# A decoder layer on one core: the last stage in two parts with four row buffers, and later transposes of three weight matrices

**Profile.** How to read it: one execution, slowest core, us unless ns; L and a number is a source line. 1 busy time by engine, 2 the same in 40 slices (tenths; PEclk the granted TensorE clock), 3 DMA queues, 4 the chain that set the end, 5 groups by cost and what they waited for, 6 DMA issues and landing times.

```text
span 808.1 us, 14421 instructions
## 1 busy us (share of the span) xinstructions
PE 726.1 (90%) x4404; PEld 557.4 (69%) x4405; DVE 507.7 (63%) x1349; ACT 301.2 (37%) x599; POOL 221.8 (27%) x280
## 2 busy tenths in 40 slices
PE   4769989999999999999988746999999999999994
PEld 3646656677666776656654534888888888888883
DVE  3777886666866677566776542466566666656663
ACT  3514455525545246443466411222222222222220
POOL 0504333326333362343422240011111111111111
PEclk9959999999999999999999986999999999999999
DMA  8568453304543044420457110101010110110100
GB/s 244 154 183 222 118 132 79 80 0 132 152 108 78 0 131 128 133 57 21 131 134 254 56 66 13 27 24 38 15 37 26 39 39 26 39 39 26 38 27 3
DMA packets 41332, 65.69 MB, mean 81 GB/s; under 512 B 11207, under 2 KB 13255, under 8 KB 41296
## 3 DMA queue, kind: packets, MB, share of 16 engines
q1 hardware_dynamic: 36768, 56.85, 26.4%
q0 software_dynamic: 2800, 8.43, 2.8%
q10 hardware_dynamic: 1728, 0.01, 0.1%
HBM read 26.43 MB, written 14.46 MB: 51 GB/s over the span
## 4 chain that ended last, share of the span: by engine, by line
PE 74%; DVE 9%; issue 6%; POOL 4%; ACT 3%; DMA 3%; SPq 0%; POOLq 0%; DVEq 0%; ACTq 0%
PE A L459 12%; PE A L460 11%; PE A L461 11%; PE B L678 4%; PE num L564 4%; PE B L529 4%; PE C L551 4%; PE den L564 3%; PE num L459 2%; PE num L461 2%; PE num L460 2%; POOL rope L932 2%; PE C L461 2%; PE C L459 2%; PE C L460 2%
## 5 line engine op out<-in xcount | busy, mean ns | idle before, releaser
L459 PE MATMUL A<-arena 128*128 128x512 f32 (+2 forms) x472 | 179.6, 380 | 7.8 <-DVE arena L1301 2.9
L460 PE MATMUL A<-arena 128*128 128x512 f32 (+2 forms) x472 | 173.8, 368 | 0.0
L461 PE MATMUL A<-arena 128*128 128x512 f32 (+2 forms) x472 | 173.6, 368 | 0.0
L1077 DVE CUSTOM_DVE_ANT_0 B<-B,cst 128x128 f32<-128x128 f32 (+3 forms) x256 | 122.8, 509 | 79.4 <-PE B L529 74.8
L459 PEld LDWEIGHTS A<-arena 128*128 128x128 f32 x472 | 91.7, 194 | 28.3 <-issue 7.5
L1301 DVE TENSOR_TENSOR arena<-B,arena 128x512 fp32r<-128x512 f32 x77 | 53.0, 688 | 80.0 <-ACT arena L882 80.0
L796 ACT ACTIVATE probsA<-C 128x512 f32<-128x512 f32 (+1 forms) x128 | 62.6, 494 | 105.0 <-PE C L551 104.4
L461 PEld LDWEIGHTS A<-arena 128*128 128x128 f32 x472 | 90.9, 193 | 14.8
L460 PEld LDWEIGHTS A<-arena 128*128 128x128 f32 x472 | 91.6, 194 | 12.3
L551 PE MATMUL C<-arena 128*128 128x256 f32 (+2 forms) x256 | 91.0, 364 | 5.9 <-ACT probsB L796 3.0
L529 PE MATMUL B<-arena 96*128 96x256 f32 (+2 forms) x256 | 82.0, 365 | 14.9 <-DVE mx L1077 9.7
(11 more groups left out here) (154 smaller groups left out, 1321.7 us busy)
## 6 DMA issues: line engine op xcount, KB each, us to landing
arena<-rope SPq DMA_DIRECT2D x192, 128.0 KB, 2.5
probsB<-sorted_rows SPq DMA_DIRECT2D x20, 256.5 KB, 2.6
sorted_rows<-ybuf SPq DMA_DIRECT2D x20, 256.0 KB, 4.0
x_in<-in_x_dram SPq DMA_DIRECT2D x4, 1024.0 KB, 6.6
rows<-in_x_dram SPq DMA_DIRECT2D x4, 1024.0 KB, 7.4
x_in<-in_ctx_dram SPq DMA_DIRECT2D x2, 1024.0 KB, 8.0
rope<-in_ctx_dram SPq DMA_DIRECT2D x2, 1024.0 KB, 8.3
probsA<-in_L_attn_w_qkv_dram SPq DMA_DIRECT2D x2, 768.0 KB, 8.1
```

Source lines behind the costliest of these rows:

```text
L459: pe.matmul(o, l_hi, r_hi, start=first, stop=False)
L460: pe.matmul(o, l_hi, r_lo, start=False, stop=False)
L461: return pe.matmul(o, l_lo, r_hi, start=False, stop=last)
L1077: a = dve.tensor_tensor_reduce(scores, scores, mask[:, S - w:S], 1.0, -3.0e38, ALU.add, ALU.max, mx[:, qt, h:h + 1])
```

**Old kernel.**

| | before |
|---|---|
| time, median of 3 runs | 808.42 us |
| the profiled execution's own time | 810.1 us |
| its span in the trace | 808.1 us |
| TensorE busy | 726.1 us (90%) |
| VectorE busy | 507.7 us (63%) |
| ScalarE busy | 301.2 us (37%) |
| GpSimd busy | 221.8 us (27%) |
| granted TensorE clock, mean | 0.962 |
| chain that ended last | PE 74%; DVE 9%; issue 6%; POOL 4%; ACT 3%; DMA 3% |

**Computes.**

```python
x = _layernorm(x + _L0_attn_ref(x, w_qkv, b_qkv, w_o, b_o))      # causal attention with rotary q, k
x = _layernorm(x + _L0_xattn_ref(x, itok, ctx, ctx, ctx))        # experts by token id, 4 matrices
x = _layernorm(x + _L0_ffn_ref(x, W_up, W_down, W_gate, W_expert))

# expert part: expert e = min(tid // 6250, 3); Wg = Wu = Wd = ctx[e]
g = silu(x @ ctx[e].T); u = x @ ctx[e].T; y = (g * u) @ ctx[e].T

# feed-forward part
logits = x @ W_gate.T                                            # 8 gates
rw = softmax(top_k(logits, 2))
shared = relu(x @ W_up.T) @ W_down.T
out = shared + sum(rw) * (x @ W_expert)
```

**Change tried.** The last stage becomes two loops one after the other. The first does z and y for the 19 sorted tiles, normalizes, and scatters each x2 row to a new DRAM tensor at the token's place in an order by expert without padding (`cpos`, computed beside `pos` and carried as one more column of each row; padding rows fall outside the bound and are dropped). The second loads 16 full tiles from there, does u, e and d, and scatters the output. Rows of the first part are loaded into four buffers, and the residual is read from them directly; ScalarE's copy is gone. silu·z is now sigmoid (ScalarE) times square (ScalarE), one VectorE multiplication instead of two. The transposes of ctx[3], W_up and W_down (LATE, twelve groups of four) are issued behind the last output projection; `prep_unit` keeps those of ctx[0] to ctx[2]. The low parts of W_expert are made by VectorE inside the first slots of the first loop.

```diff
+    x2_rows = nc.dram_tensor("x2_rows", [NTOK, D + 1], F32).ap()
...
+        EARLY = (E - 1) * KT
+        LATE = 3 * KT
...
-        A_LAST = "qkv" + "p" * ((E + 1) * KT) + "oooo"
+        A_LAST = "qkv" + "p" * EARLY + "oooo"
...
-            if isinstance(s, int) and s == STEPS - 1 and u < 3 * KT:
+            if isinstance(s, int) and s == STEPS - 1 and u < KT:
                 return (2 * KT + u,)
...
+            for c in range(2):
+                sp.dma_start(sorted_rows.rearrange("(t p) r -> p t r", p=P)[:, :, D + c:D + c + 1],
...
+            def load_x2(t):
+                j, k = number(t, 2), place_in(t, 2)
+                if later(j - 1):
+                    hold(sp, sp_passed, e_read, j - 1)
+                hold(sp, sp_passed, x2_scattered, 16 * (j + E))
...
+            for tt in range(TT):
+                out_project(NB - 1, tt)
             pe.wait_ge(b_read, nB_score(STEPS - 1, JM - 1) + 1)
             pe.wait_ge(c_read, nC_score(STEPS - 1, J - 1) + 1)
-            pe.wait_ge(raw_loaded[E + 1], 16)
-            for k in range(KT):
-                transposed((ringB + ringC)[k], E + 1, k).then_inc(down_done, 1)
-            for tt in range(TT):
-                out_project(NB - 1, tt)
+            for n in range(LATE):
+                m, k = EARLY // KT + n // KT, n % KT
+                if k == 0:
+                    pe.wait_ge(raw_loaded[m], 16)
+                if n >= 4:
+                    pe.wait_ge(prep_lo, n - 3)
+                transposed((ringB + ringC)[n % 4], m, k).then_inc(late_done, 1)
...
+            def x_slot(r, m):
+                z_part((r, m))
+                x1_transposes((r, m + 1))
+                y_part((r, m - 1))
+                gu_transposes((r, m))
+
+            def f_slot(r, m):
+                e_part((r, m), 0)
+                hid_transposes((r, m))
+                e_part((r, m), 1)
+                x2_transposes((r, m + 1))
+                d_part((r, m))
+                u_part((r, m + 1))
+
+            pe.wait_ge(a_read, DVE_LOOP + DVE_BATCH * (NB - 1) + 2 + EARLY + TT)
+            pe.wait_ge(prep_lo, LATE)
+            x1_transposes((0, 0))
+            z_part((0, 0))
+            x1_transposes((0, 1))
+            gu_transposes((0, 0))
+            with pe.Fori(0, SORTED // 4) as r:
+                for m in range(1, 5):
+                    x_slot(r, m)
...
-            with pe.Fori(1, SORTED) as i:
-                e = expert_of(i)
-                pe.wait_ge(x2_ready, i)
-                tile_transposes(4 * i - 1, 1, x2)
-                z_part(i, e, 4 * i - 2)
-                u_part(i - 1, 4 * i - 1)
-                pe.wait_ge(gu_done, i + 1)
-                tile_transposes(4 * i, 0, gu)
-                e_part(i - 1, 0)
-                pe.wait_ge(relu_done, i)
-                tile_transposes(4 * i + 1, 1, hid)
-                y_part(i, e, 4 * i)
-                pe.wait_ge(x1_loaded, 16 * i + 32)
-                tile_transposes(4 * i + 2, 0, x1_in)
-                e_part(i - 1, 1)
-                d_part(i - 1, 4 * i + 1)
...
 # ScalarE
                 act.activation(silu, ringA[0][:], ACT.Sigmoid).then_inc(sig_done, 1)
+                act.activation(sq, ringA[0][:], ACT.Square).then_inc(z_read, 1)
...
 # GpSimd
+            def x2_out_rows(t):
+                i, k = number(t, 4), place_in(t, 2)
+                if later(i):
+                    pool.wait_ge(x2_scattered, 16 * i)
+                hold(pool, pool_passed, x2_ready, i + 1)
+                pool.indirect_dma_start(x2_rows, bass.IndirectOffsetOnAxis(ap=place_ring[:, k:k + 1], axis=0), x2_out[k], None,
+                                        bounds_check=NTOK - 1, oob_is_err=False).then_inc(x2_scattered, 16)
...
 # VectorE
             scale_row(last, TT - 1, last + TT)
+            for n in range(LATE):
+                hi, lo = late_parts(n)
+                dve.wait_ge(prep_hi, EARLY + n + 1)
+                dve.tensor_tensor(lo, (ringB + ringC)[n % 4][:], hi.bitcast(F32), ALU.subtract).then_inc(prep_lo, 1)
...
+            def gated(t):
+                i = number(t, 4)
+                dve.wait_ge(z_read, i + 1)
+                dve.tensor_tensor(gu, silu, sq, ALU.mult).then_inc(gu_done, 1)
...
+            def x_slot(r, m, scale):
+                i = number((r, m), 4)
+                gated((r, m))
+                x_tile_lo(i + 1, x1T_hi, x1T_lo)
+                if scale:
+                    second_scale((r, m - 2))
+                g_tile_lo(i, guT_hi, guT_lo)
+                if not isinstance(i, int) or i > 0:
+                    second_sum((r, m - 1))
```

More of the change, by code:

```diff
@@ L176, in decoder_layer @@
         sort = sb("sort", [P, 24, NTILE])
-        gu, x2, silu, hid = rope[:, 0, 0, 0, :], rope[:, 0, 0, 1, :], rope[:, 0, 1, 0, :], rope[:, 0, 1, 1, :]
+        gu, sq, silu, hid = rope[:, 0, 0, 0, :], rope[:, 0, 0, 1, :], rope[:, 0, 1, 0, :], rope[:, 0, 1, 1, :]
+        x1_ring = [rows[:, k, 0:D + 2] for k in range(4)]
+        vv_flat = vv[:].rearrange("p a t d -> p (a t d)")
+        x2_out = [vv_flat[:, k * (D + 1):(k + 1) * (D + 1)] for k in range(2)]
+        obuf = vv_flat[:, 2 * (D + 1):2 * (D + 1) + D]
         probsB_flat = probsB[:].rearrange("p h s -> p (h s)")
-        x1_in = probsB_flat[:, 0:ROW]
-        x1_res = probsB_flat[:, ROW:2 * ROW]
+        x2_ring = [probsB_flat[:, k * (D + 1):(k + 1) * (D + 1)] for k in range(2)]
         acc = rden[:]
-        obuf = vv[:, 0, 0:2, :].rearrange("p t d -> p (t d)")
         lg = sb("lg", [P, GATES])
@@ L292, in at_out @@
         def at_out(b, tt):
-            return (3 + (E + 1) * KT if isinstance(b, int) and b == NB - 1 else A_BATCH - 1 - TT) + tt
+            return (3 + EARLY if isinstance(b, int) and b == NB - 1 else A_BATCH - 1 - TT) + tt
         def at_prep(n):
@@ L363, in max_units, with number, place_in, turn @@
             return [m for m in range(JM) if MAX_UNIT[m] == u]
+        def number(t, ring):
+            return ring * t[0] + t[1]
+        def place_in(t, ring):
+            return t[1] % ring
+        def turn(t, ring):
+            return t[0] + t[1] // ring
+        def later(value):
+            return not isinstance(value, int) or value > 0
         block = stack.enter_context(nc.Block())
@@ L443, in _, with load_x1 @@
             sp.wait_ge(scattered, 16 * NTILE)
[L444 to L452, removed]
+            def load_x1(t):
+                i, k = number(t, 4), place_in(t, 4)
+                if later(i - 3):
+                    hold(sp, sp_passed, x1_free, i - 3)
+                src = sorted_v[i, :, 0:D + 2] if isinstance(i, int) else sorted_4[bass.ds(t[0], 1), t[1], :, 0:D + 2].rearrange("o p r -> (o p) r")
+                sp.dma_start(x1_ring[k], src).then_inc(x1_loaded[k], 16)
+            def load_x2(t):
[3 more added lines that the diff above has]
+                hold(sp, sp_passed, x2_scattered, 16 * (j + E))
+                src = x2_v[j, :, :] if isinstance(j, int) else x2_2[bass.ds(t[0], 1), t[1], :, :].rearrange("o p r -> (o p) r")
+                sp.dma_start(x2_ring[k], src).then_inc(x2_loaded[k], 16)
+            for i in range(4):
+                load_x1((0, i))
+            with sp.Fori(1, SORTED // 4) as r:
+                for m in range(4):
+                    load_x1((r, m))
+            for i in range(SORTED - 3, SORTED):
+                load_x1((0, i))
+            for j in range(2):
+                load_x2((0, j))
+            with sp.Fori(1, NTILE // 2) as r:
+                for m in range(2):
+                    load_x2((r, m))
+            sp.wait_ge(out_stored, 16 * NTILE)
         @block.tensor
@@ L671, in _, with expert_of @@
             z_bank, u_bank, y_bank, d_bank = ringA[0], ringA[1], num, den
[L673 to L682, removed]
+            def expert_of(t):
+                return pe.value_load(tile_expert[0:1, bass.ds(number(t, 4), 1)], min_val=0, max_val=E - 1)
             def times(o, l_hi, l_lo, rhs):
@@ L690, in selected, with x1_transposes @@
                 return lambda k: (ctx_hi[:, e, k, :], ctx_lo[:, e, k, :])
[L692 to L695, removed]
-                times(z_bank[:], x1T_hi, x1T_lo, selected(e)).then_inc(z_done, 1)
-            def y_part(i, e, n):
-                pe.wait_ge(t_read, n + 1)
-                if not isinstance(i, int):
+            def x1_transposes(t):
+                i, k = number(t, 4), place_in(t, 4)
+                pe.wait_ge(x1_loaded[k], 16 * turn(t, 4) + 16)
+                if later(i):
+                    pe.wait_ge(xt_read, i)
+                for k4 in range(KT):
+                    mm = pe.transpose(ringB[0][:, k4 * P:(k4 + 1) * P], x1_ring[k][:, k4 * P:(k4 + 1) * P], ident)
+                mm.then_inc(xt_done, 1)
@@ new lines, in gu_transposes, with z_part @@
+            def gu_transposes(t):
+                i = number(t, 4)
+                pe.wait_ge(gu_done, i + 1)
+                if later(i):
+                    pe.wait_ge(gt_read, i)
```

(222 more changed lines are left out.)

242 lines of the change are left out of this document (110 added, 132 removed).

**Predicted.** The prediction took TensorE to bound the last stage and to stay the bound. Its terms summed to 27.7 + 9 + 4.5 + 3 - 3.5 = 40.7 us less, for a forecast of 768 us, range 760 to 783.

**Effect.** Faster: a run takes 4.3% less time than it did.

The changed kernel takes 773.98 us (median of 4 runs, 769.37 to 776.54) against 807.96 us (four executions of the kernel before): a ratio of 0.9567, 95% interval 0.9516 to 0.9618.

What follows compares the result with a forecast made beforehand.

Steps and rivals of the forecast that it cites:

- Main cause: Last stage, second part (u, e, d): run for 16 tiles instead of 19, 3 x 9.2 = 27.7 us less.
- The start of the stage: Start of the last stage: slots overlap from the second tile on, two short waits of about 2 us remain; 9 us less.
- The end of the stage: End of the last stage: no wait for its last x2, low part made ahead of the gated sums; 3 us less.
- The last attention step: Last attention step: loses eight groups of transposes of about 0.6 us from its 19 us; 4.5 us less.
- The late low parts: Gap before the last stage: twelve low parts on VectorE, 0.69 us each, pass its end by about 1 us.
- the added small operations of the sort: In the sort: the added small operations cost 2.5 us.
- The rival: First loop: slots paced by chained scatters, 8.7 us instead of 6.4, 44 us more, 812 us; chance of slower 0.03.

**Why the prediction was right, and what it mis-sized.**

The forecast was 768 us, 40.4 us less than before; the changed kernel takes 774 us, 34 us less. Most of the gain is three padded tiles fewer in the second half of the last stage. In the sum the tiles and the start came out, while the end (2.4 us), the last attention step (1.0) and the added operations of the sort (1.8 by the mean of three traces) came out worse than put. The traces differ by 38.6 us, against a sum of 40.7; the further 4.6 us between the traces and the medians stay open (below).

**Main cause, right.** The last stage is bound by TensorE, and each padded tile paid for u, e and d (the products with W_up, with gate and W_expert, and with W_down). Running these for 16 tiles instead of 19 was put at 3 x 9.2 = 27.7 us. The slot of the second loop takes 9.24 us in the trace, and a kernel with two more tiles there had a last stage 18.7 us longer (two slots are 18.5; its median rose by 16.5, with runs that spread over 4 to 7 us). Dropping three padded tiles is thus the main cause, 27.7 us of the 34 measured.

**The start of the stage, right.** Overlapping the tiles from the second on, with only two short waits left, was put at 9 us less. The last stage, from its first z to the end, went from 322.1 us (two traces) to 284.0 (three traces: 282.9, 286.0, 283.1), 38.1 less; with 27.7 for the tiles and 0.6 for the end, 9.8 remain for the start; this is a remainder, not a measurement of its own. It varies by 3 us with TensorE's clock: the first 12 us had a granted clock of 0.72 in one trace and the first 15 us 1.00 in another. With the transposes of two of the late matrices put back into the last attention step, the first matmul of z began at the lower clock level, and the last stage took 286.9 us: so most of the start's gain, about 7 us by the same sum, comes from the two loops, and the clock adds 0.9 to 4.0. The Trainium skill, "TensorE: Matmul & The Clock Gate", section "What's actually happening", says that the same kernel shows different numbers of slow matmuls at its start from run to run. These traces show such a difference at the start of a stage in the middle of a kernel: from the first z to the next transposes of loaded rows (x1) it took 4.45 us in one and 2.84 in the other.

**The end of the stage, too large.** An end that no longer waits for its last x2 was put at 3 us less. The old end held TensorE up by 2.6 us between its last x2 transposes (787.59 us) and the end of d (799.39), a stretch with 9.2 us of work; that is gone. But where the first loop hands over to the second, VectorE does the last sum, statistics and scale of the first in order ahead of the low part that the first d waits for, and TensorE is idle for 0.9 us. The chain of waits of the changed kernel shows it:

```profile
611.74 0.69 DVE ybuf L1466
...
612.55 0.62 DVE stat L1472
...
613.30 0.19 DVE mv L1474
...
614.00 0.58 POOL rstd L1138
...
614.60 0.55 DVE vv L1480
...
615.74 0.61 DVE arena L1452
...
616.39 0.50 PE den L515
```

And from the end of the last d to the end of the span it takes 9.85 us (757.65 to 767.5) where it took 8.71. What remains is 0.6 us (2.6 - 0.9 - 1.1, from one trace of each).

**The last attention step, a little too large.** Eight groups of transposes fewer were put at 4.5 us, about 0.6 us each; the step went from 21.11 to 17.59 us, 3.5 less, in all three traces. TensorE's busy time in it fell from 16.63 to 13.52 us, 0.39 us a group and not 0.6. In the kernel before, the chain of waits passes in the middle of the step through a group's transposes (0.60 us), ScalarE's copy (0.59) and VectorE's subtraction (0.70) in turn; in the changed one it starts with ScalarE's copies and exponentials for 6.7 us (437.05 to 443.7) and never comes to TensorE's transposes of weights.

**The late low parts, right in size.** The low parts of the twelve groups of weight transposes that now come behind the last output projection were to make the gap ahead of the last stage about 1 us longer. The gap, from the last normalization to the first z, stayed at 30.6 us, while the low parts of W_expert left it for the first slots; with eight of the twelve groups put back into the last attention step it took 29.6, so they do cost 1.0. Putting them back still made the kernel 2.8 us slower, 777.4 us.

**The step that failed: the added small operations of the sort, put at 2.5 us.** These eleven operations compute each row's place in the order without padding. Their own time is 2.4 us, but VectorE was on the path: in one trace TensorE stood for 2.04 us, the granted clock was 0.66 over 10 us, and the second attention step took 27.8 to 30.3 us instead of 25.0, 2.9 to 5.3 more. With the same values computed by GpSimd the step took 25.5 us (one trace), and the kernel 769.0 us against 774.5, 5.5 us less. The term was sized by the operations alone, without the slow stretch that followed TensorE's wait. In the trace with 27.8 us the wait was 1.29 us and the clock stayed full, which shows the two parts: nearly 3 us of delay, and 2 more where the clock falls.

**The rival, not seen.** Slots paced by scatters that wait for each other, at 8.7 us, would have given 812 us. A scatter of x2 took 3.8 us from issue to landing (median of 19) and slots ran at TensorE's 6.4 us: from 500 to 600 us TensorE is busy all the time and VectorE for 63 us, so it stayed the bound, as forecast. Nor did taking both a sigmoid and a square per tile bring ScalarE's table loads: the trace has one, 1.28 us, at the first sigmoid. The Trainium skill, "ScalarE: Activation LUTs", section "Table sets: the hidden batching unit", says that cheap functions, relu and copy among them, are in every set; the trace agrees, as relu and copies run there with no further load, and it shows the same of square beside the sigmoid.

**What stays open.** The mean spans of two and three traces differ by 38.6 us, the medians by 33.0 to 34. The traced executions of the changed kernel took 769.4, 771.4 and 772.5 us, under its median of 774, those of before 810.1 and 809.6, over theirs of 808. Executions that weren't traced leave only a span and a mean clock (0.961 to 0.971 for the changed kernel), so these 5 us have no place in the kernel. The clock is of the right size: the three traced executions had a mean of 0.970 to 0.972, the thirteen others a median of 0.964, and 0.7% of 770 us is some 5 us (an estimate from these figures, for a TensorE that is busy nearly all the time). That the clock is the cause, and why it is lower in most executions, was not shown.

**What to carry to other kernels.**

Where rows are padded to whole tiles for one operation, stop paying for the padding as soon as the operation is over: write the rows back densely and run the rest over full tiles, if the engine that bounds it has nothing else to wait for; its price is read off one turn of the loop. Price added work by what it does to the bounding engine, not by its own time: 2.4 us of small operations on VectorE lengthened an attention step by 2.9 to 5.3 us here, and about 0.5 us on GpSimd (25.48 us against the 25.00 of the kernel before). Small one-time work belongs on an engine that is idle at that moment.

**What the runs showed of the hardware.**

A wait of 2.04 us of TensorE in a stretch of otherwise full work was followed by matmuls at half speed (1.94 instead of 1.06 us for eight), waits of 2.03 and 2.02 us in two other executions likewise, one of 1.47 us with a fall a little later, and one of 1.29 us at the same place in a fifth was not. At the start of the last stage, too, the clock stayed full in two traces and fell right behind the first matmul in three others with the same instructions ahead. In the same kernel the clock fell at different places in different executions: in the changed kernel near 145 us in one trace and near 435 us in the next, with the same instructions; ten-microsecond windows there show 0.83 to 0.92, a loss of 1 to 2 us each (an estimate from these clocks). Comparisons of 1% in such a kernel need several executions of each, or a cut of the traces at the same instructions, as above.
